# Two changes to a written-out pipeline: a new order of its first passes, and a guard as a maximum over pairs

**Profile.** The page is one execution under the profiler, slowest core; times in us unless marked ns, Lnnn a source line. Parts: engine busy times, 40 slices in busy tenths (PEclk is TensorE's granted clock), DMA queues, the critical chain, the costliest instruction groups (busy, mean ns, idle before and its releaser), DMA issues.

```text
span 1758.8 us, 73907 instructions
## 1 busy us (share of the span) xinstructions
PE 1690.8 (96%) x30944; PEld 985.9 (56%) x30944; DVE 1526.9 (87%) x2751; ACT 1250.7 (71%) x2328; POOL 1405.4 (80%) x1264
## 2 busy tenths in 40 slices
PE   5899999999999999999999999999999999999987
PEld 2455555555555555555555555555555565555552
DVE  7688898989988999889988898898898989988966
ACT  4567687677776777866877668677777677786664
POOL 3576888878888887988889778897888888888872
PEclk9899999999999999999999999999999999999998
DMA  5113232132313322132321413314131242212240
GB/s 138 40 46 77 57 80 64 48 88 51 73 30 87 82 65 49 39 79 64 93 69 30 90 46 71 85 35 95 46 84 30 64 106 65 48 37 59 67 95 24
DMA packets 96694, 114.18 MB, mean 65 GB/s; under 512 B 42398, under 2 KB 62636, under 8 KB 96364
## 3 DMA queue, kind: packets, MB, share of 16 engines
q1 hardware_dynamic: 96364, 109.46, 26.2%
HBM read 19.22 MB, written 1.05 MB: 12 GB/s over the span
## 4 chain that ended last, share of the span: by engine, by line
PE 67%; DVE 14%; issue 7%; POOL 6%; ACT 3%; SPq 1%; DMA 1%; POOLq 0%; DVEq 0%; ACTq 0%
PE bank L709 13%; PE bank L734 9%; PE bank L793 9%; PE bank L725 7%; PE bank L810 6%; PE bank L754 5%; PE bank L771 4%; PE bank L838 3%; DVE qn L1486 3%; DVE qc L1486 3%; PE bank L853 2%; DVE ssq L1493 2%; PE bank L746 2%; PE bank L917 2%; POOL hb L1858 2%
## 5 line engine op out<-in xcount | busy, mean ns | idle before, releaser
L1813 POOL TENSOR_TENSOR AB<-qc,qn 128x512 f32<-128x512 f32 x384 | 487.1, 1274 | 123.6 <-DVE qn L1486 121.8
L1824 POOL TENSOR_TENSOR AB<-AB,rinv 128x512 f32<-128x512 f32 x384 | 391.3, 1042 | 31.0 <-DVE rinv L1511 30.9
L709 PE MATMUL bank<-wqkv,XT 128*128 128x512 f32 x768 | 381.9, 599 | 7.5 <-DVE qn L1486 5.6
L1831 POOL TENSOR_TENSOR Pb<-Pb,p_rden 128x512 f32<-128x512 f32 x192 | 200.4, 1044 | 150.1 <-DVE p_rden L1532 147.9
L1123 ACT ACTIVATE qkT<-bank 128x512 f32<-128x512 f32 x384 | 228.8, 596 | 108.8 <-PE bank L734 107.4
L1114 ACT ACTIVATE sq<-bank 128x512 f32<-128x512 f32 x384 | 228.3, 595 | 96.7 <-PE bank L709 94.7
L1486 DVE TENSOR_TENSOR qc<-bank,rt 128x512 f32<-128x512 f32 x384 | 258.6, 673 | 11.1 <-ACT sq L1114 9.4
L1493 DVE TENSOR_REDUCE ssq<-sq 128x8 f32<-128x512 f32 x384 | 258.5, 673 | 6.0 <-ACT sq L1114 5.3
L1486 DVE TENSOR_TENSOR qn<-bank,rt 128x512 f32<-128x512 f32 x384 | 261.6, 681 | 0.0
L734 PE MATMUL bank<-ident,AB 128*128 128x128 f32 x1536 | 244.7, 282 | 7.8 <-ACT qkT L1123 2.9
L793 PEld LDWEIGHTS bank<-PT,V 64*64 64x64 f32 x12288 | 198.5, 135 | 94.3 <-issue 89.5
(11 more groups left out here) (144 smaller groups left out, 2496.6 us busy)
## 6 DMA issues: line engine op xcount, KB each, us to landing
V<-V SPq DMA_DIRECT2D x672, 64.0 KB
rep<-du SPq DMA_DIRECT2D x64, 512.0 KB, 4.7
wqkv<-in_Wqkv SPq DMA_DIRECT2D x36, 256.0 KB, 3.4
XV<-XT SPq DMA_DIRECT2D x96, 64.0 KB, 2.1
wo<-in_Wo SPq DMA_DIRECT2D x6, 512.0 KB, 5.3
BC<-BC SPq DMA_DIRECT2D x8, 256.0 KB
w<-in_W SPq DMA_DIRECT2D x6, 341.0 KB, 4.6
xin<-in_x SPq DMA_DIRECT2D x4, 256.0 KB, 3.6
```

The source lines that it names most:

```text
L709: pe.matmul(R[u % 2][:], XT[:, s % NB, (u % 2) * P:(u % 2 + 1) * P], wqkv[:, (u // 2) * 512:(u // 2 + 1) * 512], start=True, stop=True).th ...
L1813: pool.tensor_tensor(AB[:, n % NAB, :], qc[:, u % 2, :], qn[:, u % 2, :], ALU.add).then_inc(rs_done, 1)
L1824: pool.tensor_tensor(o, o, r, ALU.mult).then_inc(nm_done, 1)
```

**Timings so far.**

| | us | share of the span |
|---|---|---|
| median of 3 runs (1758.06 to 1764.4) | 1759.36 | |
| the profiled execution's own time | 1760.83 | |
| its span | 1758.8 | |
| TensorE (PE) busy | 1690.8 | 96% |
| VectorE (DVE) busy | 1526.9 | 87% |
| GpSimd (POOL) busy | 1405.4 | 80% |
| ScalarE (ACT) busy | 1250.7 | 71% |
| chain that ended last: PE | | 67% |
| chain that ended last: DVE | | 14% |

**Reference program.**

```python
x = L0_attn_x                                   # (8, 256, 128)
xn = _layernorm(x)
s = mamba_block(xn, ...)                        # rms norm, projection, conv, selective scan over 256 positions
g = _silu(ffn_ref(xn, ...))
out = x + s * g

def ffn_ref(x, Wqkv, q_scale, k_scale, Wo, ln_g, ln_b, W1, b1, W2, b2):
    for i in range(DEPTH):                      # DEPTH = 6, HEADS = 16, DIM_HEAD = 64, WINDOW = 32
        x = attn_layer(shift_tokens(x), Wqkv[i], q_scale[i], k_scale[i], Wo[i]) + x
        x = ffn_layer(shift_tokens(x), ln_g[i], ln_b[i], W1[i], b1[i], W2[i], b2[i]) + x
    return x

def l2norm(t):                                  # of q and k, in every head
    return t / jnp.maximum(jnp.linalg.norm(t, axis=-1, keepdims=True), 1e-12)

def attn_layer(x, Wqkv, qs, ksc, Wo):
    q, k, v = heads(x @ Wqkv)
    q = l2norm(q) * qs
    k = l2norm(k) * ksc
    q = q * cos * scale + rotate_half(q) * sin * scale
    k = k * cos / scale + rotate_half(k) * sin / scale
    out = local_attention(q, k, v)              # windows of 32, each sees itself and the one before
    return out @ Wo
```

**Change tried.** It has two parts. First, the calls that stand ahead of the loop are put in another order on TensorE, ScalarE, VectorE and GpSimd: the same calls, none added and none left out. Second, the guard of the sums of squares, a `tensor_scalar` with the constant 1e-24, becomes a `reduce_max` over pairs: the sums are written into the first column of a tile of 64 pairs, whose second column holds 1e-24 and is filled once at the start. The four `spread` calls of the DMA queue's list keep their order.

```diff
--- before.py
+++ after.py
@@ -137,6 +137,7 @@
         self.V = m.sb("V", [P, 4, INNER])
         self.ebias = m.sb("ebias", [P, 1])
         self.eps = m.sb("eps", [P, 1])
+        self.ssq = m.sb("ssq", [P, 64, 2])
         self.edge = m.sb("edge", [P, DBLK, KC - 1])
         self.cvbe = m.sb("cvbe", [P, DBLK])
         self.const_in, self.qks_in, self.st_in = m.sem("const_in"), m.sem("qks_in"), m.sem("st_in")
@@ -231,18 +232,19 @@
             pool.memset(k.mean[:], 1.0 / DM).then_inc(made, 1)
             pool.memset(k.ebias[:], 8.0 * float(np.log(2.0))).then_inc(made, 1)
             pool.memset(k.eps[:], 1e-5).then_inc(made, 1)
+            pool.memset(k.ssq[:, :, 1], 1e-24).then_inc(made, 1)
             for g in range(2):
                 pool.memset(k.qkT[:, g, :, 0:WIN], 0.0).then_inc(made, 1)
-            pool.wait_ge(made, 5)
+            pool.wait_ge(made, 6)
             pool.wait_ge(zeroed, 2)
             pool.memset(k.V[0:WIN, 0, :], 0.0).then_inc(made, 1)
-            pool.wait_ge(made, 6)
+            pool.wait_ge(made, 7)
             pool.wait_ge(k.const_in, k.CONST_IN)
             pool.wait_ge(k.qks_in, 32)
             for tl in range(TILES):
                 for z in range(2):
                     pool.tensor_tensor(k.rt[:, z, tl], k.rot[:, z, tl], k.qks[:, 0], ALU.mult).then_inc(made, 1)
-            pool.wait_ge(made, 6 + 2 * TILES)
+            pool.wait_ge(made, 7 + 2 * TILES)
 
         @block.tensor
         def _(pe):
@@ -381,13 +383,12 @@
         inW, dbcW, outW, dupW, dbcb, Aneg, ysel = k.inW, k.dbcW, k.outW, k.dupW, k.dbcb, k.Aneg, k.ysel
         inb, dupb, outb, cvw, cvbe, edge = k.inb, k.dupb, k.outb, k.cvw, k.cvbe, k.edge
         rot, vecs, qks, wo, w1, w2 = k.rot, k.vecs, k.qks, k.wo, k.w1, k.w2
-        identb, maskb, mean, rt, qkT, V, ebias, eps = k.identb, k.maskb, k.mean, k.rt, k.qkT, k.V, k.ebias, k.eps
+        identb, maskb, mean, rt, qkT, V, ebias, eps, ssq = k.identb, k.maskb, k.mean, k.rt, k.qkT, k.V, k.ebias, k.eps, k.ssq
         sq = m.sb("sq", [P, 2, 512])
         qc = m.sb("qc", [P, 2, 512])
         qn = m.sb("qn", [P, 2, 512])
         XV = m.sb("XV", [P, 2, 2, TILES, P])
         AB = m.sb("AB", [P, NAB, 512])
-        ssq = m.sb("ssq", [P, 64])
         ssc = m.sb("ssc", [P, 64])
         lnq = m.sb("lnq", [P, 64])
         yq = m.sb("yq", [P, 64])
@@ -635,8 +636,11 @@
 
             arrange_x(0)
             take_state()
-            for n in range(4):
-                spread(0, n)
+            spread(0, 0)
+            spread(0, 1)
+            spread(0, 2)
+            spread(0, 3)
+
             for i in STEADY:
                 replicate(i - 6, 6)
                 next_qk(i, 1)
@@ -944,8 +948,8 @@
 
             qk(0, 0)
             qk(0, 1)
+            qk(0, 2)
             z_x(0)
-            qk(0, 2)
             qk(0, 3)
             qk(0, 4)
             qk(0, 5)
@@ -955,33 +959,33 @@
             turn(0, 1)
             value(0, 0)
             scores(0, 0)
+            turn(0, 2)
             value(0, 1)
-            turn(0, 2)
+            turn(0, 3)
             value(0, 2)
-            turn(0, 3)
-            value(0, 3)
             scores(0, 1)
             qk(1, 0)
+            value(0, 3)
+            turn_p(0, 0)
             qk(1, 1)
-            turn_p(0, 0)
+            turn(0, 4)
+            turn(0, 5)
             qk(1, 2)
-            turn(0, 4)
+            values_out(0, 0)
+            turn_p(0, 1)
+            scores(0, 2)
             qk(1, 3)
-            values_out(0, 0)
-            turn(0, 5)
+            turn(0, 6)
             qk(1, 4)
-            scores(0, 2)
-            turn_p(0, 1)
-            qk(1, 5)
-            qk(1, 6)
-            turn(0, 6)
             values_out(0, 1)
             turn(0, 7)
+            qk(1, 5)
+            scores(0, 3)
+            qk(1, 6)
             qk(1, 7)
-            scores(0, 3)
             turn_p(0, 2)
+            values_out(0, 2)
             value(1, 0)
-            values_out(0, 2)
             turn_p(0, 3)
             value(1, 1)
 
@@ -1301,49 +1305,49 @@
 
             square(0, 0)
             square(0, 1)
-            z_tap(0)
             square(0, 2)
             square(0, 3)
             square(0, 4)
             guess_q(0, 0)
             square(0, 5)
+            z_tap(0)
             square(0, 6)
             copy_qk(0, 0)
             square(0, 7)
             copy_qk(0, 1)
             copy_v(0, 0)
             guess_q(0, 1)
+            copy_qk(0, 2)
             copy_v(0, 1)
-            copy_qk(0, 2)
+            copy_qk(0, 3)
             expo(0, 0)
             copy_v(0, 2)
-            copy_qk(0, 3)
+            square(1, 0)
             copy_v(0, 3)
-            square(1, 0)
             expo(0, 1)
+            copy_p(0, 0)
             square(1, 1)
-            copy_p(0, 0)
+            copy_qk(0, 4)
+            copy_qk(0, 5)
             square(1, 2)
-            copy_qk(0, 4)
+            copy_o(0, 0)
+            copy_p(0, 1)
             square(1, 3)
-            copy_qk(0, 5)
-            copy_o(0, 0)
+            copy_qk(0, 6)
             square(1, 4)
-            z_silu(0)
-            copy_p(0, 1)
+            copy_o(0, 1)
+            copy_qk(0, 7)
             expo(0, 2)
             square(1, 5)
+            z_silu(0)
+            expo(0, 3)
             square(1, 6)
-            copy_qk(0, 6)
-            copy_o(0, 1)
-            copy_qk(0, 7)
             square(1, 7)
             copy_p(0, 2)
-            expo(0, 3)
+            guess_q(1)
             copy_v(1, 0)
-            guess_q(1)
+            copy_o(0, 2)
             copy_p(0, 3)
-            copy_o(0, 2)
             copy_v(1, 1)
 
             for i in STEADY:
@@ -1490,7 +1494,7 @@
                 if not is_step(s):
                     return
                 dve.wait_ge(sq_done, 8 * s + u + 1)
-                dve.reduce_sum(ssq[:, 8 * u:8 * u + 8], sq[:, u % 2, :].rearrange("p (h d) -> p h d", d=DH), AX_X)\
+                dve.reduce_sum(ssq[:, 8 * u:8 * u + 8, 0], sq[:, u % 2, :].rearrange("p (h d) -> p h d", d=DH), AX_X)\
                    .then_inc(ss_done, 1)
 
             def guard_q(s, h=0):
@@ -1498,7 +1502,7 @@
                     return
                 q = part(s, h)
                 dve.wait_ge(ss_done, 4 * h + 4 if s == 0 else 8 * s + 8)
-                dve.tensor_scalar(ssc[:, q], ssq[:, q], 1e-24, None, ALU.max).then_inc(ssc_done, 1)
+                dve.reduce_max(ssc[:, q], ssq[:, q, :], AX_X).then_inc(ssc_done, 1)
 
             def norm_q(s, h=0):
                 if not is_step(s):
@@ -1646,45 +1650,45 @@
             sum_squares(0, 1)
             rotate(0, 2)
             sum_squares(0, 2)
+            sum_squares(0, 3)
             rotate(0, 3)
-            sum_squares(0, 3)
             guard_q(0, 0)
             rotate(0, 4)
             norm_q(0, 0)
             sum_squares(0, 4)
+            sum_squares(0, 5)
             rotate(0, 5)
-            sum_squares(0, 5)
             rotate(0, 6)
             sum_squares(0, 6)
-            rotate(0, 7)
             sum_squares(0, 7)
             guard_q(0, 1)
+            rotate(0, 7)
             softmax(0, 0)
             norm_q(0, 1)
             sum_p(0, 0)
+            softmax(0, 1)
+            sum_squares(1, 0)
+            rotate(1, 0)
+            sum_p(0, 1)
             z_conv(0)
-            rotate(1, 0)
-            sum_squares(1, 0)
-            softmax(0, 1)
+            sum_squares(1, 1)
             rotate(1, 1)
-            sum_squares(1, 1)
-            sum_p(0, 1)
             rotate(1, 2)
             sum_squares(1, 2)
+            softmax(0, 2)
+            sum_squares(1, 3)
             rotate(1, 3)
-            sum_squares(1, 3)
-            softmax(0, 2)
             rotate(1, 4)
             sum_squares(1, 4)
             sum_p(0, 2)
+            softmax(0, 3)
             rotate(1, 5)
             sum_squares(1, 5)
+            sum_p(0, 3)
+            sum_squares(1, 6)
+            sum_squares(1, 7)
             rotate(1, 6)
-            sum_squares(1, 6)
-            softmax(0, 3)
-            sum_squares(1, 7)
             guard_q(1)
-            sum_p(0, 3)
             rotate(1, 7)
             norm_q(1)
 
@@ -1872,29 +1876,29 @@
             rotate_sum(0, 1)
             rotate_sum(0, 2)
             rotate_sum(0, 3)
+            normalise(0, 0)
             rotate_sum(0, 4)
-            normalise(0, 0)
             normalise(0, 1)
             rotate_sum(0, 5)
-            rotate_sum(0, 6)
             normalise(0, 2)
             normalise(0, 3)
+            normalise(0, 4)
+            rotate_sum(0, 6)
+            normalise_p(0, 0)
+            normalise(0, 5)
+            normalise(0, 6)
             rotate_sum(0, 7)
-            normalise(0, 4)
-            normalise(0, 5)
-            normalise_p(0, 0)
             rotate_sum(1, 0)
-            normalise(0, 6)
+            normalise_p(0, 1)
+            rotate_sum(1, 1)
+            rotate_sum(1, 2)
```

(7 more changed lines are left out.)

**Estimate beforehand.** The prediction took the kernel as bound by TensorE, busy 1186.75 of 1200 us in a loop stretch. The start's -4 us and the guard's +1 us made -3 us, so 1756 us, between 1748 and 1762.

**After the run.** The edit hardly moved the run time (-0.41%).

With both changes the kernel takes 1752.16 us (1751.25 to 1757.65) against 1759.36 us, a ratio of 0.9959 with a 95% interval of 0.9948 to 0.9971: about 7.2 us less. The span of the profiled execution is 1749.2 us against 1758.8, a larger difference than that of the medians.

What follows compares the result with a forecast made beforehand.

Steps and rivals of the forecast that it cites:

- The start: Before the loop fills: the better order of calls on the engines gives about 4 us together.
- The waits of TensorE: From 24 to 125 us TensorE idles 15.9 us; a better order can give back a part of that.
- the mean clock of 0.92: TensorE's granted clock averages 0.92 from 24 to 125 us; stated, with no gain in us attached.
- The first guard: Guard on 32 columns at the start, 0.75 us: a maximum over pairs that does not wait gives about 0.5 us.
- rinv: Small VectorE operation at the start, 1.26 us: GpSimd waits for it before its fifth sum, about 1 us less.
- The convolution and the table loads: At the start: convolution behind two softmax steps, silu's table loads off the second step's squares, estimated at 1 to 4 us.
- The guard in the loop: Over 47 steps: 3.3 us more if all lies on the path; counted as 1 us more.
- The price of the longer instruction: Loop guard reading 128 numbers a row instead of 64: 0.27 us instead of 0.20, so 0.07 more.
- GpSimd is idle beside the guard: In the loop step shown, GpSimd is idle there, so the guard has no wait to lose.
- the loop carries the gain to the end: The loop keeps its own pace, so it should carry a gain from the start through to the end.

**Why the prediction was right about the direction and too small in size.**

**The main cause.** The time fell by 7.2 us (1759.36 to 1752.16, ratio 0.9959), and the largest part that the traces show is the new order of the start. The stretch from the first query matmul to the softmax of step 2 shrank from 91.37 us (92.34 in a second trace of the kernel before) to 83.75, and with the order alone to 85.30, with the guard alone only to 89.50. Of the 7.6 us with both, 3.5 are shorter waits of TensorE, and 4.1 are the same 1349 matmuls done faster: TensorE did 16.7 us of its work there at the lower clock before (18.7 in the second trace) and 6.4 us after, with the order alone 8.8. The new guard, which no longer waits for GpSimd, adds its part in the loop. In time, the order alone gave 1754.74 us (0.9969), 5.5 us less than the kernel before that ran beside it, and the guard alone 1755.48 us (0.9973), 4.8 us less.

**The start was forecast to give about 4 us.** The waits of TensorE were sized about right: it idles 3.5 us less. What the forecast left out is the clock. It named the mean clock of 0.92 in its first paragraph and gave it no term in its sum. After TensorE stood idle (2.42 us at once, ahead of 55.23 us), its clock was at the lower level of 1.2 GHz for 6.8 us while it was full, and the same pair of query matmuls went from 1.12 to 2.08 us. Where such a low stretch goes with a shorter stall, the stall saves its own length and half of the slow work behind it. That the clock has its part, beside the waits, is shown in two ways. In all eight traces the busy time of the start, less half of what was done at the lower clock, is the same within 1 us (67.3 to 68.3, filler taken off). And with work added, five matmuls whose result nobody reads, put in TensorE's idle time in the old order, the three low stretches from 38 to 80 us were gone and the kernel took 1753.45 us (0.9960). How much of those 7 us is the clock was not separated, as the one traced execution was the slowest of its four.

The Trainium skill says in "TensorE: Matmul & The Clock Gate", section "What's actually happening", that the lower clock is the state of rest and that activity releases the full one. The traces agree: in every one the first transpositions take 0.42 us each, and the last ones ahead of the query matmuls take 0.27 in the four traces whose clock had risen by then; in the other four the first query matmuls still ran at the lower level. A stall alone does not settle it, though: with both changes one of 2.02 us had no low stretch behind it, and the same stall of 1.55 us was followed by one in the trace with filler and by none in a trace of before. So the size of the clock's part differs from execution to execution.

**The first guard and rinv, the last VectorE operation of the inverse norm, were forecast to give 0.5 and 1 us.** They took 0.75 and 1.26 us and now take 0.21 and 0.19, so both were sized right. For rinv it is the order's doing: it took 0.19 us with the old guard and only those moves of the new order that stand up to the second guard of step 0, and 1.25 us with the new guard in the old order. The guard's wait goes by either change (0.17 and 0.22 us). But taken off by themselves these waits did not shorten TensorE's: with these opening moves alone the kernel took 1757.87 us (0.9989, interval 0.9978 to 1.0001), and TensorE idled 15.72 us in the start, as before.

**The convolution and the table loads were forecast to give 1 to 4 us.** In the kernel before, TensorE's stall of 2.4 us ended with a chain that passed the convolution: VectorE's softmax stood behind the convolution and a piece of step 1, and ScalarE's exponential waited 3.27 us for that softmax. But with the convolution moved on VectorE alone, and two pieces of step 1 with it, nothing was gained (1761.8 us, 1.0007): the stall became one of 3.8 us at the next query matmul. Neither this move nor the opening moves made the gain of the whole new order; a call moved on one engine changed which call of the others waits. The table loads were not tried alone.

**The guard in the loop was forecast to cost 1 us.** This step was wrong in its sign. The price of the longer instruction was right (0.27 us forecast, 0.286 measured, 0.196 before), and it was paid on the path: of the 44 intervals from one guard of the loop to the next, the 34 that begin with an old guard that did not wait are 2.1 us longer in sum with both changes, in the middle case by 0.09 us. But that GpSimd is idle beside the guard, so that it has no wait to lose, was read off one pass. Over all passes of the first trace of before, GpSimd was at work at the start of 19 of the 49 guards, and ten guards of the loop took over 0.35 us, up to 0.77; the intervals that begin with these ten are 2.5 us shorter in sum with both changes. Against the second trace of before, where one guard took 1.20 us, the same count gives 1.9 us longer and 5.0 us shorter. With the maximum over pairs none of 49 took over 0.29 us, 18 of them started while GpSimd was at work. What the wait costs is seen at one guard: from it to the next guard it is 37.17 us where it took 0.20 us, 38.16 where it took 1.20, 37.25 with the new one. So the new guard pays about 2 us in the loop and saves 2.5 to 5. The loop took 1539.0 to 1542.2 us in six traces with the old guard and 1538.3 and 1538.6 in the two with the new one. With the new guard alone the kernel took 1755.48 us (0.9973).

The Trainium skill says in "SBUF — State Buffer", section "Who interferes with whom", that VectorE shares a pair of SBUF ports with GpSimd and that this is an exclusive lock, that `tensor_scalar` can run in a mode that takes it, that an operation with two inputs in SBUF contends with GpSimd's reads, and that `tensor_reduce` never contends on this chip. The traces agree on all three: 1.31 us for a `tensor_scalar` that began 0.01 us behind a GpSimd product, 1.26 us for rinv, 0.29 us for a reduction beside one.

**That the loop carries the gain to the end was right.** Counted from the first query matmul, the lead is 7.6 us at the guard of step 3 (of 0 to 47) and 8.0 us at that of step 47. The traced spans differ by 9.6 us, more than the medians, in part because the first trace of before had one more low stretch of 6.8 us near its end: from the last guard on it took 78.3 us, against 76.2 with both changes and 76.1 in the second trace of before.

**Open.** The order alone and the guard alone give 5.5 and 4.8 us, together 10.3, and both at once 7.2. The intervals are about 2 us to either side, so they may simply add up to less than it seems, or both save in part the same waits in the start. The runs do not tell which, and so they do not tell either whether the order is worth more than the guard in the time of the kernel.

**What to carry to other kernels.**

Before giving a price to an idle stretch of TensorE, look at the granted clock of the stretch behind it: a stall may cost its own length and again half of the slow stretch. Where the clock is not yet on record, compare the duration of a known matmul instead. Compare two starts by more than one trace each, since the place of the low stretches can make a difference of 1 to 3 us that no change made. Count a collision between two engines over all passes and in more than one execution, since it may hang on where a DMA lands; an instruction that cannot collide was worth its fixed price of 0.09 us here. Here a new order on one engine's list only moved the wait; the start became 6.1 us shorter with the lists of all four engines in the new order.

**What the runs showed of the hardware.**

- An operation of 64 columns with a constant, `tensor_scalar` on fp32 in SBUF, took 0.196 us when GpSimd was idle and up to 1.31 us when a GpSimd product had just begun; it then ended about 0.05 us behind GpSimd's instruction. A reduction of twice as many numbers took 0.286 us in either case.
- The mean granted clock on record differs between executions of one kernel and goes with the time: of 35 executions of the kernel before, the eight at a mean clock of 0.994 took 1756.7 to 1760.8 us, the four at 0.989 took 1760.2 to 1765.5 us. It is not all of the gain: with both changes two executions at 0.994 took 1751.3 and 1752.0 us.
- Ahead of the first record of the clock the profile prints 1.00, though four query matmuls took 3.75 us there, and 1.96 at full clock.
- The same stall of TensorE can be followed by a low stretch or not: behind 1.55 us of idle time four transpositions took 1.08 us in one trace and 0.63 in another.
- More matmuls can make a kernel faster: with five useless ones in idle time it took 1753.45 us, without them 1759 to 1760.
